# An integer softmax: full-width passes on VectorE, or chunks over VectorE, ScalarE and GpSimd

## What was changed

The four chunks now go one by one through the softmax. ScalarE does the clamp (a Relu with a bias of -30 x0, on numbers that stay shifted by it) and the quotient; the shift is taken out again by the bias of the powers. GpSimd computes the floors of the constants. VectorE keeps the row maxima, the subtraction, the rounding of the quotient and the polynomial, each by chunks. The Relu on `ia` is gone: the last copies from PSUM to `ptb` take the maximum with zero. TensorE's filler matmuls wait for another step, and the transposes wait for VectorE directly.

```diff
@@ -54,6 +54,7 @@
 SLOTS = 4
 SLOTS_C = 8
 CAP = P
+QUOTIENT_STEP, POWER_STEP = (9, 11, 14, 16), (12, 15, 17, 18)
 TURN = P + 4 * E
 KEYS_VECTOR = 6
 KEYS = 4
...
@@ -485,7 +486,7 @@
             pool.memset(causal_b[:, :], 0.0)
             pool.memset(expert_rows[:, :, :], 1.0)
             pool.memset(rnd, RND)
-            pool.memset(exponent, (127.0 + N_SHIFT) * TWO23)
+            pool.memset(exponent, 127.0 * TWO23)
             pool.memset(pair_ones[:, :], 1.0)
             pool.memset(signs[:, 0:1], -TWO23)
             pool.memset(signs[:, 1:3], TWO23)
@@ -568,7 +569,36 @@
 
             pool.wait_ge(sem["s_ready"], TILES_A)
             pool.memset(arena_q[:, 3072:4096], 0.0).then_inc(sem["zeroed"], 1)
-            for n in range(2, 6):
+            norm_root(2)
+
+            def integer_constants():
+
+                def c(i):
+                    return tiny[:, i:i + 1]
+
+                pool.wait_ge(sem["sc_round"], 1)
+                link(pool.tensor_tensor(c(31), c(29), c(29), ALU.mult))
+                pool.tensor_scalar(c(40), c(29), -LN2, None, ALU.mult)
+                pool.tensor_scalar(c(41), c(29), INT_B, None, ALU.mult)
+                link(pool.tensor_scalar(c(42), c(31), INT_C / INT_A, None, ALU.mult))
+                raw = tiny[:, 40:43]
+                near, off, fl = tiny[:, 44:47], tiny[:, 48:51], tiny[:, 52:55]
+                link(pool.tensor_tensor(near, raw, signs[:, :], ALU.add))
+                link(pool.tensor_tensor(near, near, signs[:, :], ALU.subtract))
+                pool.tensor_tensor(off, near, raw, ALU.subtract)
+                link(pool.tensor_tensor(fl, raw, signs[:, :], ALU.mult))
+                link(pool.tensor_scalar(fl, fl, -1.0, TWO23 * TWO23, ALU.mult, ALU.add))
+                link(pool.tensor_scalar(fl, fl, 0.0, 1.0, ALU.max, ALU.min))
+                link(pool.tensor_tensor(off, off, fl, ALU.mult))
+                pool.tensor_tensor(near, raw, off, ALU.add)
+                link(pool.tensor_scalar(off, off, 2.0 ** 100, 0.0, ALU.mult, ALU.max))
+                link(pool.tensor_scalar(off, off, 1.0, None, ALU.min))
+                link(pool.tensor_tensor(fl, near, off, ALU.subtract))
+                pool.tensor_scalar(c(59), c(52), -float(N_SHIFT), None, ALU.mult)
+                pool.tensor_scalar(c(56), c(52), -1.0, None, ALU.mult).then_inc(sem["aux_in"], 1)
+
+            integer_constants()
+            for n in range(3, 6):
                 norm_root(n)
             pool.wait_ge(sem["rstd_ready"], 6)
             norm_root(6)
@@ -706,17 +736,44 @@
                                scale=tiny[:, 30:31]).then_inc(sem["scalar_step"], 1)
 
 
-            act.wait_ge(sem["sc_round"], 2)
-            for i in range(4):
+            def clamped(i, shifts):
+
+                part = ia[:, i * 512:(i + 1) * 512]
+                act.wait_ge(sem["sc_round"], shifts)
+                act.activation(part, part, ACT.Relu, bias=tiny[:, 59:60]).then_inc(sem["scalar_step"], 1)
+
+            def quotient(i, clamps):
+
+                part = slice(i * 512, (i + 1) * 512)
+                act.wait_ge(sem["scalar_step"], clamps)
+                act.activation(ib[:, part], ia[:, part], ACT.Identity, bias=tiny[:, 58:59], scale=tiny[:, 57:58])\
+                    .then_inc(sem["scalar_step"], 1)
+
+            def powers(i):
+
+                act.wait_ge(sem["sc_round"], 7 + i)
                 act.activation(power[i].bitcast(I32), ib[:, i * 512:(i + 1) * 512], ACT.Identity, bias=exponent, scale=-TWO23)\
                     .then_inc(sem["scalar_step"], 1)
 
-            for i in range(4):
-                act.wait_ge(sem["sc_round"], 3 + i)
-                act.activation(ia[:, i * 512:(i + 1) * 512], ia[:, i * 512:(i + 1) * 512], ACT.Relu).then_inc(sem["pb_done"], 1)
+            act.wait_ge(sem["aux_in"], 2)
+            clamped(0, 2)
+            clamped(1, 3)
+            act.wait_ge(sem["sc_round"], 4)
+            quotient(0, 7)
+            clamped(2, 5)
+            quotient(1, 8)
+            powers(0)
+            clamped(3, 6)
+            quotient(2, 10)
+            powers(1)
+            quotient(3, 13)
+            powers(2)
+            powers(3)
+
+            act.wait_ge(sem["sc_round"], 14)
             for i in range(2, 4):
                 act.wait_ge(sem["ptb_psum"], i + 1)
-                act.activation(ptb[:, 1, 4 * (i % 2):4 * (i % 2) + 4, :], bk(4 + i).rearrange("p (a n) -> p a n", a=4), ACT.Copy)\
+                act.activation(ptb[:, 1, 4 * (i % 2):4 * (i % 2) + 4, :], bk(4 + i).rearrange("p (a n) -> p a n", a=4), ACT.Relu)\
                     .then_inc(sem["ptb_second"], 1)
 
 
@@ -1183,46 +1240,44 @@
             scale_of(c(22), c(28), c(29))
             v.tensor_tensor(c(30), c(26), c(29), ALU.mult).then_inc(sem["sc_round"], 1)
 
-            link(v.tensor_tensor(c(31), c(29), c(29), ALU.mult))
-            v.tensor_scalar(c(40), c(29), -LN2, None, ALU.mult)
-            v.tensor_scalar(c(41), c(29), INT_B, None, ALU.mult)
-            link(v.tensor_scalar(c(42), c(31), INT_C / INT_A, None, ALU.mult))
-            raw = tiny[:, 40:43]
-            near, off, fl = tiny[:, 44:47], tiny[:, 48:51], tiny[:, 52:55]
-            link(v.tensor_tensor(near, raw, signs[:, :], ALU.add))
-            link(v.tensor_tensor(near, near, signs[:, :], ALU.subtract))
-            link(v.tensor_tensor(off, near, raw, ALU.subtract))
-            link(v.tensor_tensor(near, raw, signs[:, :], ALU.mult))
-            link(v.tensor_scalar(near, near, TWO23 * TWO23, None, ALU.is_lt))
-            link(v.tensor_tensor(off, off, near, ALU.mult))
-            link(v.tensor_tensor(near, raw, off, ALU.add))
-            link(v.tensor_tensor(off, near, raw, ALU.is_gt))
-            link(v.tensor_tensor(fl, near, off, ALU.subtract))
-            x0, b_int, c_int = c(52), c(53), c(54)
-            v.tensor_scalar(c(55), x0, float(N_SHIFT), None, ALU.mult)
-            v.tensor_scalar(c(56), x0, -1.0, None, ALU.mult)
-            link(v.reciprocal(c(57), x0))
-
-            link(v.tensor_scalar(c(58), c(57), -0.5, -0.5, ALU.mult, ALU.add))
-            v.wait_ge(sem["scalar_step"], 6)
+            b_int, c_int = c(53), c(54)
             a3 = ia.rearrange("p (r n) -> p r n", n=N)
             mrow = rowv[:, 0, :]
-            link(v.tensor_reduce(mrow, a3, X, ALU.max))
-            link(v.tensor_tensor(a3, a3, mrow.unsqueeze(2).broadcast_to([P, 32, N]), ALU.subtract))
-            link(v.tensor_scalar(ia, ia, c(55), None, ALU.max))
-            link(v.tensor_scalar(ib, ia, c(57), c(58), ALU.mult, ALU.add))
-            v.tensor_scalar(ib, ib, RND, RND, ALU.add, ALU.subtract).then_inc(sem["sc_round"], 1)
-            v.wait_ge(sem["sc_round"], 2)
-            link(v.scalar_tensor_tensor(ia, ib, c(56), ia, ALU.mult, ALU.add))
-            link(v.scalar_tensor_tensor(ic, ia, b_int, ia, ALU.add, ALU.mult))
+
+            def shift(i):
+                rows = slice(HG * i, HG * (i + 1))
+                v.tensor_tensor(a3[:, rows, :], a3[:, rows, :], mrow[:, rows].unsqueeze(2).broadcast_to([P, HG, N]), ALU.subtract)\
+                    .then_inc(sem["sc_round"], 1)
+
+            for i in range(4):
+                v.wait_ge(sem["scalar_step"], 3 + i)
+                ins = v.tensor_reduce(mrow[:, HG * i:HG * (i + 1)], a3[:, HG * i:HG * (i + 1), :], X, ALU.max)
+            link(ins)
+            shift(0)
+            shift(1)
+            v.wait_ge(sem["aux_in"], 2)
+            link(v.reciprocal(c(57), c(52)))
+            v.tensor_scalar(c(58), c(57), -0.5, -0.5, ALU.mult, ALU.add).then_inc(sem["sc_round"], 1)
+            shift(2)
+            shift(3)
 
             for i in range(4):
                 part = slice(i * 512, (i + 1) * 512)
-                v.wait_ge(sem["scalar_step"], 7 + i)
+                v.wait_ge(sem["scalar_step"], QUOTIENT_STEP[i])
+                v.tensor_scalar(ib[:, part], ib[:, part], RND, RND, ALU.add, ALU.subtract).then_inc(sem["sc_round"], 1)
+                v.wait_ge(sem["sc_round"], 7 + i)
+                link(v.scalar_tensor_tensor(ia[:, part], ib[:, part], c(56), ia[:, part], ALU.mult, ALU.add))
+                ins = v.scalar_tensor_tensor(ic[:, part], ia[:, part], b_int, ia[:, part], ALU.add, ALU.mult)
+            link(ins)
+
+            for i in range(4):
+                part = slice(i * 512, (i + 1) * 512)
+                v.wait_ge(sem["scalar_step"], POWER_STEP[i])
                 v.scalar_tensor_tensor(ia[:, part], ic[:, part], c_int, power[i], ALU.add, ALU.mult).then_inc(sem["sc_round"], 1)
             for i in range(2):
                 v.wait_ge(sem["ptb_psum"], i + 1)
-                v.tensor_copy(ptb[:, 0, 4 * i:4 * i + 4, :], bk(4 + i).rearrange("p (a n) -> p a n", a=4)).then_inc(sem["ptb_first"], 1)
+                v.tensor_scalar(ptb[:, 0, 4 * i:4 * i + 4, :], bk(4 + i).rearrange("p (a n) -> p a n", a=4), 0.0, None, ALU.max)\
+                    .then_inc(sem["ptb_first"], 1)
 
```

(6 more changed lines are left out.)

## The computation

```python
def int_softmax(q, s):
    ln2 = 0.6931471805599453
    a, b, c = (0.35815147, 1.353, 0.344)
    q = q - jnp.max(q, axis=-1, keepdims=True)
    x0_int = jnp.floor(-ln2 / s)
    q = jnp.maximum(q, N_SHIFT * x0_int)
    z = jax.lax.stop_gradient(jnp.floor(q / x0_int))
    r = q - x0_int * z
    b_int = jnp.floor(b / s)
    c_int = jnp.floor(c / (a * s * s))
    poly = (r + b_int) * r + c_int
    exp_int = jnp.maximum(ste_floor(poly * jnp.exp2(N_SHIFT - z)), 0.0)
    return exp_int / jnp.sum(exp_int, axis=-1, keepdims=True)
...
attn = jnp.einsum('bhnd,bhmd->bhnm', q, k)
a_int, s = quant_act_int(attn)
p = int_softmax(a_int, s)
o = jnp.einsum('bhnm,bhmd->bhnd', p, v)
```

## Baseline

| what | us |
|---|---|
| time, median of 3 runs (lowest to highest) | 489.38 (489.19 to 493.21) |
| the profiled execution: time, span | 488.86, 487.1 |
| busy in the span: TensorE, VectorE, ScalarE, GpSimd | 415.5, 341.8, 193.6, 64.4 |
| from the start of ScalarE's rounding to the last product with the powers | 218.39 to 237.40 |

### One profiled run, no edit

The page is one execution under the profiler, slowest core; times in us unless marked ns, Lnnn a source line. Parts: engine busy times, 40 slices in busy tenths (PEclk is TensorE's granted clock), DMA queues, the critical chain, the costliest instruction groups (busy, mean ns, idle before and its releaser), DMA issues.

```text
span 487.1 us, 8361 instructions
## 1 busy us (share of the span) xinstructions
PE 415.5 (85%) x3276; PEld 319.0 (65%) x3276; DVE 341.8 (70%) x870; ACT 193.6 (40%) x406; POOL 64.4 (13%) x88
## 2 busy tenths in 40 slices
PE   0998899999999997431878987899999897999996
PEld 0897788888898887210433442566666554699995
DVE  5496899977667622689972235888995687876764
ACT  3464723513523101112400112887885043256761
POOL 4128068590000000000010000000000100000000
PEclk9999999999999999555957999999999998999999
DMA  8990200000000200997061589514203200009910
GB/s 270 353 256 2 87 1 1 1 1 0 2 0 1 86 1 21 384 377 254 1 210 49 182 280 357 213 50 131 89 3 98 77 1 1 0 8 339 306 41 24
DMA packets 37177, 55.55 MB, mean 114 GB/s; under 512 B 1016, under 2 KB 31240, under 8 KB 37136
## 3 DMA queue, kind: packets, MB, share of 16 engines
q1 hardware_dynamic: 37136, 54.99, 33.6%
HBM read 54.72 MB, written 0.26 MB: 113 GB/s over the span
## 4 chain that ended last, share of the span: by engine, by line
PE 66%; DVE 21%; issue 8%; ACT 3%; POOL 1%; DMA 1%; POOLq 0%; DVEq 0%
PE bank L1676 11%; PE scores L1639 9%; PE scores L2186 6%; PE scores L1998 4%; PE bank L2032 3%; PE scores L1658 3%; PE scores L2204 2%; PE bank L2014 2%; PE bank L2204 2%; PE scores L1571 2%; PE scores L2014 2%; PE scores L1928 2%; PE bank L1692 1%; PE scores L1888 1%; PE bank L1678 1%
## 5 line engine op out<-in xcount | busy, mean ns | idle before, releaser
L660 ACT ACTIVATE sb_prob<-scores,sb_nmax 128x1024 f32<-128x1024 f32 x16 | 17.8, 1113 | 56.3 <-DVE sb_nmax L970 56.2
L1639 PE MATMUL scores<-sb_cols_hi,sb_qs 128*128 128x512 f32 x128 | 38.7, 404 | 1.1 <-ACT sb_prob L662 1.1
L522 POOL TENSOR_TENSOR sb_rstd<-sb_var,sb_half 128x2 f32<-128x2 f32 x8 | 5.6, 704 | 242.5 <-DVE sb_var L864 242.4
L1534 PE MATMUL scores<-sb_identb 128*128 128x512 bf16 x88 | 21.8, 403 | 12.7 <-DVE sb_pt L1214 12.7
L964 DVE TENSOR_REDUCE sb_mx<-scores 128x1 f32<-128x1024 f32 x16 | 19.6, 1223 | 15.8 <-PE scores L1644 15.7
L1676 PE MATMUL bank<-sb_pt,sb_ctx 128*128 128x256 f32 x128 | 29.0, 379 | 0.0
L1639 PEld LDWEIGHTS scores<-sb_cols_hi,sb_qs 128*128 128x128 f32 x128 | 22.9, 188 | 6.4 <-ACT sb_prob L662 1.3
L1676 PEld LDWEIGHTS bank<-sb_pt,sb_ctx 128*128 128x128 f32 x128 | 23.7, 190 | 2.9
L1534 PEld LDWEIGHTS scores<-sb_identb 128*128 128x128 bf16 x88 | 8.9, 104 | 25.4 <-issue 17.2
L821 ACT ACTIVATE sb_arena_q<-scores,sb_cols 128x128 f32<-128x128 f32 x64 | 21.6, 373 | 6.1 <-PE scores L2186 4.9
L1998 PE MATMUL scores<-sb_xnt,sb_arena_q 32*128 32x512 f32 x128 | 18.2, 639 | 3.4 <-DVE sb_mxd L1323 2.9
(11 more groups left out here) (510 smaller groups left out, 1176.7 us busy)
## 6 DMA issues: line engine op xcount, KB each, us to landing
sb_ctx<-in_ctx SPq DMA_DIRECT2D x6, 1024.0 KB, 7.4
sb_xnt<-in_ctxt SPq DMA_DIRECT2D x8, 512.0 KB, 4.1
sb_ring<-in_w1b SPq DMA_DIRECT2D x4, 1024.0 KB, 8.0
sb_ring<-in_w2b SPq DMA_DIRECT2D x4, 1024.0 KB, 9.9
sb_wA<-in_w1b SPq DMA_DIRECT2D x4, 1024.0 KB, 5.1
sb_wA<-in_w2b SPq DMA_DIRECT2D x4, 1024.0 KB, 8.3
sb_ring<-in_w2a SPq DMA_DIRECT2D x3, 1024.0 KB, 7.5
sb_ring<-in_w1a SPq DMA_DIRECT2D x2, 1024.0 KB, 7.2
```

The source lines that it names most:

```text
L1534: mm(bank, identb[:, :], identb[:, :].unsqueeze(1).broadcast_to([P, 4, P]), start=True, stop=True)
L1639: mm(bk(j), qs[k % 2][:, part, c, :], columns[:, c, j * 512:(j + 1) * 512], start=n == 0, stop=n == 3 * KC - 1)
```

## A guess before measuring

VectorE was taken to bound the softmax: first quotient at 224.8 us, four quarters of 1.7 us to 231.6, plus 2.74 gives 234.3 instead of 237.4. About 3 us gained: 486.4 us, range 484.6 to 489.4.

## Measured

New time over old: 0.996, so close to no change.

| what | before | after |
|---|---|---|
| median of 20 runs each (lowest to highest), us | 492.57 (489.19 to 494.78) | 490.47 (489.35 to 491.15) |
| ratio of after to before, 95% interval | | 0.996 (0.9944 to 0.9976) |
| the profiled execution: time, span, us | 488.86, 487.1 | 489.73, 487.9 |
| busy: TensorE, VectorE, ScalarE, GpSimd, us | 415.5, 341.8, 193.6, 64.4 | 418.8, 338.9, 196.6, 67.5 |
| start of ScalarE's rounding to end of the last product, us | 218.39 to 237.40: 19.01 | 218.34 to 236.43: 18.09 |

The change makes the kernel 0.4% faster, about 2 us. Two things do not fit a simple reading. The median of before is 3.2 us above the 489.38 us that three runs had given: 3 of its 20 executions lie at 489.2 to 489.4 us, and the other 17, an upper cluster, at 491.5 to 494.8 us.

What follows compares the result with a forecast made beforehand.

Steps and rivals of the forecast that it cites:

- The starting point: 489.38 us: Whole kernel before the change: 489.38 us from three runs, against which the forecast of 486.4 us was set.
- What bounds the stage: VectorE alone, to 237.4 us: Softmax: waits run through ScalarE's rounding until 221.2 us, then through VectorE alone up to 237.4 us.
- Maxima done at 221.9 us, first subtraction at 222.6 us: Softmax start: chunked row maxima end at 221.9 us, about 1.7 us earlier; first subtraction ends at 222.6.
- GpSimd's constants "just in time" at 222.5 us: Softmax constants: GpSimd's 17 small operations, 0.19 us each plus twelve waits of 0.07, end near 222.5 us.
- First quotient at 224.8 us: Softmax on ScalarE: starts at 222.7 us, quarter passes of 0.70 us each, first quotient at 224.8 us.
- VectorE needs 1.7 us per quarter: Softmax on VectorE: 0.32 + 0.59 + 0.59 us and 0.2 us of waits per quarter; four end at 231.6 us.
- Products with the powers, 2.74 us: Softmax end: the product with the powers adds 2.74 us and ends at 234.3 instead of 237.4 us.
- the 3 us foretold: Whole kernel: about 3 us gained, because the softmax ends earlier and what follows moves with it.
- The Relu passes were not on the path: Softmax: the Relu passes that fall away were not on the chain of waits; no size given.
- What follows moves with it: After the softmax: later work starts earlier by the same amount, about 3 us.
- The gap behind the earlier fillers, in which the clock might fall: TensorE behind its earlier filler matmuls: a falling clock would lose some of the gain; allowed for in the range.
- The rival, GpSimd at 0.70 us for each operation: Softmax constants: come at 230.3 us, products end at 241.9, kernel 493.9 us; chance 0.06 for slower by over 1%.

Runs made afterwards that it cites:

- the plain kernel: The kernel before, unchanged, run again beside the kernel before with the earlier fillers alone; median 492.34 us there.

## Review

### Why the prediction was wrong on the time and half right on the mechanism

The measured main cause, as far as it is known: VectorE's chain through the softmax became 0.92 us shorter, 19.01 to 18.09 us from ScalarE's rounding to the last product with the powers. That part repeats: four traces of kernels with the old softmax show 19.01 or 19.02 us, three with the new one 18.07 to 18.09. The measured gain is 2.1 us in medians (492.57 to 490.47 us, ratio 0.996). What is beyond the chain is put down to TensorE's clock elsewhere. 17 of 20 executions of the kernel before lie above 491.5 us, and in a traced one of these about 3 us went in the routing of the last layer, where 20 filler matmuls ran mostly at half clock (6.83 instead of 4.48 us). None of the 20 timed executions of the changed kernel lies above 491.2 us. With 13 fillers more in the routing of both kernels, the medians were 489.5 and 488.03 us, 1.47 us apart. In return the profiled execution of the changed kernel lost about 1.6 us around 262 us, where products ran at half clock. An estimate from these rows: 0.92, plus 3 us in 17 of 20 executions (2.55 on average), less 1.6 gives 1.9 us, if that loss is usual; this was not shown.

Why the changed kernel pays the 3 us less often is open. It can pay them: with its fillers ahead of the softmax's transposes held back, a traced execution took 491.18 us, and the routing's 20 fillers 7.02 us. In six traces with the routing as it was, these fillers took 4.48 us when the eight products of TensorE some 9 us ahead of them had run mostly at half clock (3.61 to 3.68 us, four traces), and 6.83 or 7.02 us when those had run at full clock (1.99 us, two traces).

Point by point:

- *The starting point: 489.38 us.* This step failed, and it alone puts the time outside the range of 484.6 to 489.4 us. Three runs had caught the lower cluster; 20 runs have their median at 492.57 us. With 13 more fillers in the routing, at full clock in the trace, and nothing else changed, the kernel before takes 489.5 us.
- *What bounds the stage: VectorE alone, to 237.4 us.* Right. After the change, too, VectorE works without a gap from 225.92 us to the last product.
- *Maxima done at 221.9 us, first subtraction at 222.6 us.* Right: 221.84 and about 222.5.
- *GpSimd's constants "just in time" at 222.5 us.* Missed: 223.82. One operation took 0.19 to 0.27 us, and a dependent one began about 0.28 us after the one before it; two took 0.61 and 0.49 us while VectorE subtracted, which makes about 0.7 of the 1.3 us. ScalarE's clamp waited for them until 223.85. With the floors left out and one operation in their place, the last product came 1.18 us earlier.
- *First quotient at 224.8 us.* Missed by the constants: 225.89. The quarter passes of ScalarE, put at 0.70 us, took 0.71 (clamp) and 0.80 (quotient).
- *VectorE needs 1.7 us per quarter.* Mis-sized: 1.92 for the first (225.92 to 227.84), 7.77 for the four instead of 6.8. The rounding took 0.43 instead of 0.32. The fused pass takes 2.35 us on 2048 elements and 0.75 on 512; by these two an operation has a fixed part of 0.22 us, paid four times instead of once. A quarter of the long pass, 0.59, was the wrong price, and 0.2 us of waits did not cover it. The trace before held a nearer price: the four products with the powers, on 512 elements each, take 2.74 us, 0.69 each. The Trainium skill states such a cost in "VectorE: DVE Perf Modes", section "The TRN2 errata — SBUF-src ops pay a fixed extra latency per instruction": operations that read SBUF pay a fixed cost per instruction, which many small tiles pay each. The trace agrees, with these 0.22 us.
- *Products with the powers, 2.74 us.* Right, 2.74. So the last product ended at 236.43 and not at 234.3: 1.1 us from the late first quotient, 1.0 from the quarters, and the gain in the chain is 0.92 and not 3 us. That the whole gain, 2.1 us, comes near the 3 us foretold is luck: more than half of it is not from this chain.
- *The Relu passes were not on the path.* In agreement: VectorE's first copy follows its last product at once in both kernels.
- *What follows moves with it.* Not so in single executions. The clock rises and falls at another place relative to the work in each of them: at the last product of the softmax the profiled execution of the changed kernel was 0.97 us ahead of before, at 266 us it was 0.74 behind. The Trainium skill, in "TensorE: Matmul & The Clock Gate", section "What's actually happening", tells that one kernel shows different numbers of cold matmuls from run to run. Here the trace agrees: the same 20 fillers in the routing took 4.48 and 6.83 us in two executions of the kernel before.
- *The gap behind the earlier fillers, in which the clock might fall.* It did not in the trace of the changed kernel: the clock was 1.00 from 234 to 242 us. It can: with the earlier fillers alone in the kernel before, the clock fell behind them and the second reciprocal came 0.81 us later, and the ratio was 0.9996 (0.9965 to 1.0028). With the fillers of the changed kernel held back, the ratio was 0.9955 (0.9924 to 0.9985): the gain does not need them early. Whether their place changes how often an execution is long is not decided: with the earlier fillers alone 4 of 12 lie above 492 us, of the plain kernel beside them 23 of 35.
- *The rival, GpSimd at 0.70 us for each operation.* It did not come; 0.19 to 0.27 us were usual.

### What to carry to other kernels

Before a pass is cut into quarters so that engines overlap, price the quarter by a row of that size, as the trace often has one: here four quarters of a fused pass cost 3.0 us where the whole cost 2.35, and that ate much of what left the engine. Moving tiny dependent operations to an idle engine is free only until the next consumer is ready; here they came 1.3 us too late. Where TensorE's clock rises and falls inside the kernel, read the spread of many runs before a change of 1% is judged, and find the place that makes the clusters, for 13 filler matmuls in the routing were worth more (3.1 us) than the change.

### What the hardware showed that was not expected

- Filler matmuls that are to hold the clock can be what is waited for: 20 of them in the routing took 4.48 us at full clock and 6.83 us when the clock had fallen ahead of them, and the counting matmuls behind them began 2.75 us later (417.44 against 420.19 us).
- Two of GpSimd's 17 small operations took 0.61 and 0.49 us, the others 0.19 to 0.27. They ran while VectorE did its subtractions (221.88 to 223.17 us); in two more executions of kernels with the same code they took 0.62 and 0.48. A subtraction of the same shape (128x3) had taken 0.20 us while VectorE ran its maxima, so the form of the operation does not explain it. In all three traces of this code the same two operations met the subtractions, so it is not shown that the overlap is the cause.
